# Recurrence layer with an int8-style product: the bias of the recurrence moved from a TensorE row to the split of the scan's result

**Profile.** The page is one execution under the profiler, slowest core; times in us unless marked ns, Lnnn a source line. Parts: engine busy times, 40 slices in busy tenths (PEclk is TensorE's granted clock), DMA queues, the critical chain, the costliest instruction groups (busy, mean ns, idle before and its releaser), DMA issues.

```text
span 1644.1 us, 29314 instructions; the slowest of 8 cores (1615.4 to 1644.1 us)
## 1 busy us (share of the span) xinstructions
PE 1603.7 (98%) x10296; PEld 1020.1 (62%) x10296; DVE 1099.0 (67%) x1666; ACT 758.3 (46%) x1248; POOL 654.0 (40%) x264
## 2 busy tenths in 40 slices
PE   6979999999999999999999999999999999999995
PEld 5645656666666656656666666665665666666652
DVE  6865665676666667667667666666766766766665
ACT  5453434444444444444444444444444444444445
POOL 5442242443443443444344344344344434434430
PEclk9978889999999999999999999999999999999997
DMA  9641212222222122222222222222222222222112
GB/s 299 188 103 59 71 52 84 65 78 84 66 79 87 62 90 78 73 76 78 84 65 78 84 65 78 86 64 90 78 71 78 78 83 66 78 84 65 39 45 71
DMA packets 107506, 135.60 MB, mean 82 GB/s; under 512 B 79712, under 2 KB 79712, under 8 KB 106976
## 3 DMA queue, kind: packets, MB, share of 16 engines
q1 hardware_dynamic: 107072, 133.72, 25.8%
q10 hardware_dynamic: 288, 0.01, 0.0%
HBM read 81.27 MB, written 33.55 MB: 70 GB/s over the span
## 4 chain that ended last, share of the span: by engine, by line
PE 92%; DVE 2%; ACT 2%; DMA 1%; issue 1%; POOL 1%; SPq 0%; DVEq 0%; ACTq 0%; POOLq 0%
PE psb L371 39%; PE psa L325 39%; PE psc L391 13%; DMA XT<-xT 1%; PE psc L343 1%; POOL xl L255 1%; DVE pool L489 0%; PE psa L391 0%; DMA qT<-qb 0%; DVE pool L483 0%; DVE stats L497 0%; POOL wbl L260 0%; ACT pool L713 0%; DVE pool L519 0%; DVE pool L443 0%
## 5 line engine op out<-in xcount | busy, mean ns | idle before, releaser
L284 POOL TENSOR_TENSOR hl<-gS,hh 128x1024 bf16<-128x1024 f32 x64 | 138.4, 2163 | 481.4 <-ACT hh L690 481.4
L255 POOL TENSOR_TENSOR xl<-XT,xh 128x1024 bf16<-128x1024 f32 x64 | 146.2, 2285 | 423.8 <-ACT xh L654 423.8
L465 DVE SCALAR_TENSOR_TENSOR pool<-psb,pool 128x512 f32<-128x512 f32 x128 | 88.3, 691 | 289.8 <-PE psb L371 289.5
L325 PE MATMUL psa<-xh,wbh 128*128 128x256 bf16 x2048 | 251.6, 277 | 11.1 <-ACT wbh L660 9.0
L325 PE MATMUL psa<-xl,wbh 128*128 128x256 bf16 x2048 | 248.5, 275 | 1.7 <-POOL xl L255 1.7
L325 PE MATMUL psa<-xh,wbl 128*128 128x256 bf16 x2048 | 249.3, 276 | 0.0
L371 PE MATMUL psb<-wch,hl 128*128 128x512 bf16 x1024 | 245.7, 383 | 0.0
L371 PE MATMUL psb<-wcl,hh 128*128 128x512 bf16 x1024 | 245.7, 383 | 0.0
L371 PE MATMUL psb<-wch,hh 128*128 128x512 bf16 x1024 | 245.7, 383 | 0.0
L471 DVE SCALAR_TENSOR_TENSOR stats<-stats,small 128x1 f32<-128x1 f32 x192 | 224.5, 1169 | 22.1 <-DVE stats L522 0.8
L391 PE MATMUL psc<-qrs,qT 128*128 128x512 bf16 x992 | 230.8, 387 | 6.5 <-DMA qT<-qb 6.5
(11 more groups left out here) (85 smaller groups left out, 1499.4 us busy)
## 6 DMA issues: line engine op xcount, KB each, us to landing
XT<-xT SPq DMA_DIRECT2D x64, 512.0 KB, 3.5
pool<-x SPq DMA_DIRECT2D x64, 512.0 KB, 4.4
y<-pool SPq DMA_DIRECT2D x64, 512.0 KB, 2.8
pool<-wcT SPq DMA_DIRECT2D x4, 1024.0 KB, 9.5
pool<-rhsT SPq DMA_DIRECT2D x7, 512.0 KB, 10.0
pool<-wbT SPq DMA_DIRECT2D x3, 1024.0 KB, 14.8
pool<-wbT SPq DMA_DIRECT2D x2, 512.0 KB, 6.9
qT<-qb SPq DMA_TRANSPOSE x64, 3.1
```

The costliest lines, as they stand in the source:

```text
L255: e.tensor_tensor(xl[c & 1][:, h * 1024:(h + 1) * 1024], XT[m % 2][:], xh[c & 1][:, h * 1024:(h + 1) * 1024], OP.subtract).then_inc(g_xl, 1)
L284: e.tensor_tensor(hl[c & 1][:, h * 1024:(h + 1) * 1024], gS[:, h * 1024:(h + 1) * 1024], hh[c & 1][:, h * 1024:(h + 1) * 1024], OP.subtrac ...
L325: ins = e.matmul(ps1[b][:, jo * CT:(jo + 1) * CT], wt[:, kk * D + j * 128: kk * D + (j + 1) * 128], xt[p][:, kk * CT:(kk + 1) * CT], start ...
L465: e.scalar_tensor_tensor(zh, ps2[h][:], 1.0, zh, OP.mult, OP.add, accum_out=sc(i, f"szn{h}")).then_inc(v_z, 1)
```

**Timings so far.**

| what | value |
|---|---|
| time, median of 3 runs | 1646.81 us (1645.15 to 1653.07) |
| profiled execution: its time | 1645.64 us |
| profiled execution: span of the slowest core | 1644.1 us |
| spans of cores 0 to 3 | 1642.5 to 1644.1 us, mean granted clock 0.973 to 0.975 |
| spans of cores 4 to 7 | 1615.4 to 1618.5 us, mean granted clock 0.992 or 0.993 |
| TensorE matmuls busy | 1603.7 us (98%) |
| VectorE busy | 1099.0 us (67%) |
| ScalarE busy | 758.3 us (46%) |
| GpSimd busy | 654.0 us (40%) |

**Computes.**

```python
# per core: x is [8192, 1024]; Wb, Wc, rhs are 1024 x 1024
lam    = sigmoid(log_lambda_raw)
x_b    = x @ Wb.T + bb
h_t    = lam * h_(t-1) + (1 - lam) * x_b_t        # scan over 8192 steps
a      = layernorm(h @ Wc.T + bc + x) * gamma + beta
n      = layernorm(x + a)
s_l    = max(|n|, row) / 127 ;  s_r = max(|rhs|, column) / 127
acc    = round(n / s_l) @ round(rhs / s_r)        # integers
y      = layernorm(n + acc * s_l * s_r)
```

**Change tried.**

`bias_row` and the row added to `bcr` are gone. bb/(1-lambda) (`bbc`, one value per partition and 128-column block) is added where `gS` is split: ScalarE writes the high part in four instructions of 128x256 instead of one of 128x1024, and the low part is made by VectorE in four instructions instead of by GpSimd in one. In the first passes of VectorE and ScalarE the work on rhs stands ahead of the first `z_evac`. `csr` is copied later in its pass, `scale_row` comes one group of `mm1` later, and at the end `q_round(NT - 1)` stands ahead of `mm3_evac(NT - 3, ps1)`.

```diff
@@ TensorE
-                def bias_row():
-                    e.wait_ge(v_bb, 2)
...
-                        ins.then_inc(p_bc, 1)
...
                 for s in range(-2, NT - 2):
                     c, h = (s + 2) // 2, s % 2
+                    mm1(c, 2 * h)
                     if s == 2:
                         scale_row()
-                    mm1(c, 2 * h)
                     mm1(c, 2 * h + 1)
                     if 0 <= s - 2:
                         mm3(s - 2, 0)
                         mm3(s - 2, 1)
-                    if s == 0:
-                        bias_row()
@@ VectorE
+                def h_lo(m):
+                    c, h = m // 2, m % 2
+                    if c >= 2:
+                        e.wait_ge(p_m2, 4 * c - 4)
+                    for j in range(4 * h, 4 * h + 4):
+                        e.wait_ge(a_hh, 8 * c + j + 1)
+                        e.scalar_tensor_tensor(hl[c & 1][:, j * CT:(j + 1) * CT], gS[:, j * CT:(j + 1) * CT],
+                                               bbc[:, j:j + 1], hh[c & 1][:, j * CT:(j + 1) * CT],
+                                               OP.add, OP.subtract).then_inc(v_hl, 1)
...
+                h_lo(0)
                 for k in range(2, NDT):
                     wc_lo(k)
+                h_lo(1)
+
+                scan(4)
+                rhs_max(0)
+                rhs_max(1)
+                scan(5)
+                rhs_max(2)
+                rhs_clip(0)
+                rhs_clip(1)
+                rhs_max(3)
+                rhs_clip(2)
+                for j in range(4, 8):
+                    rhs_max(j)
+                    rhs_clip(j - 1)
+                z_evac(0, 0)
+                z_evac(0, 1)
+                norm1_t(0)
+                rhs_clip(7)
+                norm1_r(0)
+                h_lo(2)
+                scan(6)
+                absmax(0)
+                scan(7)
+                q_round(0)
+                h_lo(3)
+                z_evac(1, 0)
+                for s in range(2, NT - 2):
                     i = s - 1
+                    z_evac(i, 1)
+                    norm1_t(i)
+                    norm1_r(i)
                     scan(2 * (s + 2))
+                    absmax(i)
+                    if s == 2:
...
+                            e.tensor_copy(csr[:, h * 512:(h + 1) * 512], ps3[h][:]).then_inc(v_csr, 1)
                     scan(2 * (s + 2) + 1)
+                    q_round(i)
+                    mm3_evac(s - 2)
+                    h_lo(s + 2)
                     z_evac(s, 0)
...
                 absmax(NT - 1)
+                q_round(NT - 1)
                 mm3_evac(NT - 3, ps1)
-                q_round(NT - 1)
@@ ScalarE
-                    e.copy(hh[c & 1][:, h * 1024:(h + 1) * 1024], gS[:, h * 1024:(h + 1) * 1024]).then_inc(a_hh, 1)
+                    for j in range(4 * h, 4 * h + 4):
+                        e.activation(hh[c & 1][:, j * CT:(j + 1) * CT], gS[:, j * CT:(j + 1) * CT], AF.Identity,
+                                     bias=bbc[:, j:j + 1], scale=1.0).then_inc(a_hh, 1)
@@ GpSimd
-                    if s + 2 < NH:
-                        h_lo(s + 2)
```

More of the change, by code:

```diff
@@ L115, in build_nc @@
             "g_iota v_id v_set a_lam v_om a_wh v_wl g_wl a_ch v_cl")
-        v_bb, p_bc, v_bc = sems("v_bb p_bc v_bc")
         v_mx, v_cs, a_rA, v_rc, a_rq, p_cs, v_csr = sems("v_mx v_cs a_rA v_rc a_rq p_cs v_csr")
         ld_rT = sems("ld_rT0 ld_rT1")
-        a_xh, g_xl, p_m1, v_scan, a_hh, g_hl = sems("a_xh g_xl p_m1 v_scan a_hh g_hl")
+        a_xh, g_xl, p_m1, v_scan, a_hh, v_hl = sems("a_xh g_xl p_m1 v_scan a_hh v_hl")
         g_xc, g_xb, p_m2, v_z, v_s1, v_t, a_s1, v_r1 = sems("g_xc g_xb p_m2 v_z v_s1 v_t a_s1 v_r1")
@@ L265, in x_rows @@
                     if i < 2:
-                        e.wait_ge(v_bc, 2)
+                        e.wait_ge(ld_bc, 16)
                         e.wait_ge(v_cl, 2)
@@ L277, in x_rows @@
                     e.tensor_tensor(X[i % 4], X[i % 4], bet[:], OP.add).then_inc(g_xb, 1)
[L279 to L285, removed]
                 x_lo(0)
@@ L364, in mm2 @@
                     if h == 0:
-                        e.wait_ge(a_hh, 2 * c + 2)
+                        e.wait_ge(a_hh, 8 * c + 8)
                     idx = 0
@@ L368, in mm2 @@
                         if t == 2 and h == 0:
-                            e.wait_ge(g_hl, 2 * c + 2)
+                            e.wait_ge(v_hl, 8 * c + 8)
                         for kk in range(NDT):
+                            if i == 0 and h == 0 and t == 0:
+                                e.wait_ge(a_ch, kk + 1)
+                            if i == 0 and h == 0 and t == 1:
+                                e.wait_ge(v_cl, kk + 1)
                             ins = e.matmul(ps2[h][:], ht[p][:, kk * CT + to: kk * CT + to + 128],
@@ L448, in scan @@
                     if c:
-                        e.wait_ge(a_hh, 2 * (c - 1) + g // 2 + 1)
-                        e.wait_ge(g_hl, 2 * (c - 1) + g // 2 + 1)
+                        e.wait_ge(a_hh, 8 * (c - 1) + 2 * g + 2)
+                        e.wait_ge(v_hl, 8 * (c - 1) + 2 * g + 2)
                         e.wait_ge(v_scan, 2 * (n - 4) + 2)
@@ L558, in _ @@
                 e.wait_ge(v_om, 5)
[L560 to L564, removed]
                 e.wait_ge(v_set, 11)
@@ L570, in _ @@
                     scan(2 + k)
+                h_lo(0)
                 for k in range(2, NDT):
                     wc_lo(k)
-                for s in range(0, NT - 2):
-                    i = s - 1
[L575 to L588, removed]
-                    scan(2 * (s + 2))
[L590 to L599, removed]
-                    scan(2 * (s + 2) + 1)
[L601 to L622, removed]
@@ new lines, in _ @@
+                h_lo(2)
[6 more added lines that the diff above has]
+                for s in range(2, NT - 2):
+                    i = s - 1
+                    z_evac(i, 1)
+                    norm1_t(i)
+                    norm1_r(i)
+                    scan(2 * (s + 2))
+                    absmax(i)
+                    if s == 2:
+                        e.wait_ge(p_cs, 1)
+                        e.wait_ge(a_rq, 2)
+                        for h in range(2):
+                            e.tensor_copy(csr[:, h * 512:(h + 1) * 512], ps3[h][:]).then_inc(v_csr, 1)
+                    scan(2 * (s + 2) + 1)
+                    q_round(i)
+                    mm3_evac(s - 2)
+                    h_lo(s + 2)
@@ L677, in rhs_q @@
                     e.wait_ge(v_rc, j + 1)
-                    if j < 2:
-                        e.wait_ge(p_bc, 2)
-                    else:
+                    if j >= 2:
                         e.wait_ge(ld_rT[j % 2], 16 * (j // 2))
@@ L757, in _ @@
                 rhs_A(2)
-                for s in range(0, NT - 2):
-                    i = s - 1
[L760 to L769, removed]
+                rhs_q(0)
+                rhs_q(1)
+                rhs_A(3)
+                x_hi(4)
+                rhs_q(2)
+                rhs_A(4)
+                rhs_q(3)
+                h_hi(2)
+                rhs_A(5)
+                rhs_q(4)
+                rhs_A(6)
+                rhs_q(5)
+                rhs_A(7)
+                rhs_q(6)
+                norm1(0)
+                rhs_q(7)
+                x_hi(5)
+                norm2(0)
+                scale_q(0)
+                h_hi(3)
+                for s in range(2, NT - 2):
+                    i = s - 1
+                    norm1(i)
                     if s + 4 < NH:
                         x_hi(s + 4)
[L772 to L785, removed]
+                    norm2(i)
+                    scale_q(i)
                     h_hi(s + 2)
[L787 to L790, removed]
+                    norm3(s - 2)
                 for i in range(NT - 3, NT):
```

**Outcome.** Run time went down by 1.7%.

The changed kernel took 1618.15 us (median of 4 runs, lowest 1617.30), beside 1645.98 us (4 runs) for the kernel before: a ratio of 0.9832, 95% interval [0.9809, 0.9854], or 27.8 us less. The forecast was 1633 us.

What follows compares the result with a forecast made beforehand. TensorE was taken to bound the loop, its pace unchanged; 10 to 14 us gained in the opening and 2 us at the end sum to 12 to 16 us, taken as 14, giving 1633 us, range 1604 to 1641 us.

Steps and rivals of the forecast that it cites:

- Its sum: Opening and end of the kernel: 10 to 14 us plus 2 us gained, 12 to 16 us, taken as 14.
- an earlier integer product: Opening, TensorE: first integer product at about 98 to 103 us instead of 112.65 us, 10 to 14 us gained.
- its other case: Opening's waits and clock: if shorter waits spare the granted clock of 0.81, the time falls to about 1606 us.
- The loop keeps its pace: Loop: TensorE bounds it, VectorE has 128 us to spare of 400 for the low part; pace unchanged.
- The eight maxima and seven clips delay the first evacuation to 74 to 80 us: Opening, VectorE: rhs work ahead of the first evacuation; second tile's product starts 0 to 4 us earlier.
- the first integer product starts at 98 to 103 us: Opening, behind the norms without rhs work between them: was 112.65 us, 10 to 14 us gained.
- The last rounding can start 2 us earlier: End: it starts when ScalarE is through, at 1622.84 us instead of 1624.88 us.
- The clock of 0.81 stays: After the opening's waits: clock still granted at 0.81, no gain counted; if spared, about 1606 us.
- The likeliest case: Whole kernel: 14 us gained in opening and end, 1633 us; chance 0.75 for faster by over 0.5%.
- VectorE delays the evacuation by 0.4 us in every pass: Loop: split instructions make TensorE wait 0.4 us in each of 62 passes, about 1658 us; chance of slower 0.07.

**Why the forecast of the size failed.**

The main cause of the measured 27.8 us is not the row but the clock: some 24 us of it. On the chip that measured them, the kernel before ran its TensorE at a granted clock of 0.81, on cores 0 to 3 of the profiled execution, from about 102 to 264 us. That is worth some 24 us: on the two further chips where it was frequent, its executions with this stretch took 1643.6 to 1647.5 us, those without it 1620.6 to 1621.8 us. The changed kernel has no such stretch. Where the kernel before had none either, the change gave 1618.45 against 1621.19 us, a ratio of 0.9982 [0.9971, 0.9992]: 3 us.

So two steps of the forecast failed, with opposite signs. Its sum counted 10 to 14 us for an earlier integer product, of which most did not come; and it put the clock at nothing, which gave 24 us. That 1618 us lies between the forecast 1633 us and the 1606 us of its other case is luck: neither case had both terms right.

The stretch hangs on one wait. In the kernel before, TensorE waits 4.42 us (core 3) for the last of the eight rhs maxima, ahead of the transposes of the rhs scales, restarts near 93 us at a clock of 0.50, reaches 1.00 at about 99 us and falls to 0.81 at about 103 us. With 24 unread matmuls put into that wait, and everything else kept, all three runs that count took 1620.4 to 1620.9 us, beside a kernel before with the stretch in six of seven. With the transposes of the scales moved one group later, which also takes the wait away, four runs took 1622.4 to 1623.9 us, beside ten of 13 with the stretch. The changed kernel reaches these transposes after the last maximum and does not wait there.

Point by point:

- *The loop keeps its pace, since TensorE is busy for 400 of 400 us and the low part is wanted almost a pass later.* Right: 400 of 400 us after. With the split alone moved the kernel took 1647.3 us, a ratio of 1.003 [0.9995, 1.0065].
- *The eight maxima and seven clips delay the first evacuation to 74 to 80 us, and the second tile's product starts 0 to 4 us earlier.* Right in the main: 77.69 us on the slowest core, and the product started at 71.4 to 78.6 us on the eight cores, where the kernel before had 76.3 to 80.0 us. On the slowest core 10.66 us of waiting stood where the row had been. With the row alone left out of the kernel before, two runs took 1621.5 and 1621.9 us, as the kernel before did without the stretch. Putting 48 unread matmuls of the row's shapes back into the changed kernel cost nothing: 1617.25 us.
- *Behind it the norms are free of rhs work, and the first integer product starts at 98 to 103 us, a gain of 10 to 14 us.* This is the step that failed in the sum. It started at 104.7 to 112.0 us, where the kernel before had 110.6 to 114.4 us. The forecast followed the product's transposed operand, and passed over another part of the same diff: the copy of the rhs scales had been moved behind the second tile's maximum. The product does not read this copy, but it is written to the PSUM bank (`ps3`) that the copy empties, and waits until that is done: 9.09 us on the slowest core, with a restart at half pace. With the copy and the transposes put back into their old places the product starts at 99.6 to 103.1 us, as forecast, and the kernel takes 1607.34 us, 14 us below the 1621.39 us of the kernel before on that chip. The 10 to 14 us were there to be had; the same change gave most of them back.
- *The last rounding can start 2 us earlier.* It did: 0.18 us behind ScalarE instead of 2.04 us. What that is worth was not measured by itself. The last product's wait for its operand was 7.71 us before, and 4.51 and 7.8 us in two profiles of the changed kernel.
- *The clock of 0.81 stays; if shorter waits spare it, the time is about 1606 us.* This is the step that decided the size. The likeliest case took the stretch for a fixed cost, and it went, some 24 us. The other case foresaw this, beside the sum and not in it; the time was 1618 us and not 1606 us for want of the 10 us above. Its condition was not met either: the changed kernel's waits of 10.66 and 9.09 us are longer than the 4.42 and 4.82 us before, and only the one ahead of the transposes is gone. Cores 4 to 7, 26 us earlier with the same instructions, were evidence in the profile that it was no fixed cost: what a change does for the cores that are held back is not what it does for the kernel.
- *VectorE delays the evacuation by 0.4 us in every pass, 1658 us.* Did not happen: in the changed kernel TensorE has no idle time between 310 and 710 us.

What stays open: why this restart sets the stretch off and others do not, and what else it takes: in single executions it comes on some cores and not on others. On cores 4 to 7 of the profiled execution of the kernel before the same restart was not followed by it, nor was the one near 78 us in the changed kernel, which comes out of a wait of 10.66 us at the same clock of 0.50. With the row left out and a wait of 14.41 us at the same place, two of four runs were free of it. Two of the chips showed the stretch in only one of 32 runs of the kernel before.

**What to carry to other kernels.**

Compare the cores before the instructions: where cores with the same program differ in span and granted clock, a change can move the time by the clock alone, and the cores that were not held back show what the order of the work is worth. Work taken off an engine is only gained if no other engine's chain ends at the same place; filling the suspected wait with work that nobody reads tests that in one run. And where a stage waits for several things, follow each of them through the diff, the small ones and the bank that it writes too: here a copy of 1.28 us that empties this bank, moved by 10 us with its transposes, cost 10.8 us.

**What the runs showed of the hardware.**

The granted clock took three levels. 1.00 (2.4 GHz) in the loop, 0.50 (1.2 GHz) after a wait of TensorE, and between these two 0.81, which is neither. The Trainium skill, "TensorE: Matmul & The Clock Gate", section "Seeing it yourself", describes a limiter on current that takes a whole die to 13/16 of its clock, 81.2%, and holds it there while the load lasts. The level agrees with the 0.81 here, and one execution of the changed kernel agrees with the rest: in 1923.83 us all four cores of one die had mean clocks of 0.81 or 0.82, the other four of 0.99. The stretch does not: between 310 and 710 us all eight cores were granted 1.00 with TensorE busy for 398 to 400 of 400 us, the stretch ended near 264 us on core 3 with TensorE busy throughout, and it came on pairs of neighbouring cores. In one run of the kernel before, the spans of cores 0 to 7 were 1618.8, 1615.1, 1643.3, 1643.1, 1619.4, 1616.8, 1641.2 and 1644.0 us.

VectorE took over the low parts, 82.0 us of work between 310 and 1500 us, and was still less busy: 259.9 instead of 271.9 us in the 400 us from 310 us on. Groups by line (busy us, mean ns), of the kernel before, core 3, and then of the changed kernel, core 4:

```profile
L471 DVE SCALAR_TENSOR_TENSOR stats<-stats,small 128x1 f32<-128x1 f32 x147 | 181.6, 1235 | 16.5 <-DVE stats L478 0.7 <-DVE stats L522 0.3
L519 DVE SCALAR_TENSOR_TENSOR pool<-pool 128x1024 f32<-128x1024 f32 x49 | 91.5, 1867 | 9.5 <-DVE pool L515 9.5
L273 POOL TENSOR_TENSOR pool<-pool,bcr 128x1024 f32<-128x1024 f32 x49 | 163.3, 3333 | 0.0
```

```profile
L454 DVE SCALAR_TENSOR_TENSOR stats<-stats,small 128x1 f32<-128x1 f32 x147 | 101.4, 690 | 16.4 <-DVE stats L475 0.5 <-DVE stats L505 0.3
L440 DVE SCALAR_TENSOR_TENSOR hl<-gS,small,hh 128x256 bf16<-128x256 f32 x196 | 82.0, 479 | 0.6 <-issue 0.6
L502 DVE SCALAR_TENSOR_TENSOR pool<-pool 128x1024 f32<-128x1024 f32 x49 | 60.0, 1225 | 9.2 <-DVE pool L498 9.2
L272 POOL TENSOR_TENSOR pool<-pool,bcr 128x1024 f32<-128x1024 f32 x49 | 115.2, 2350 | 0.0
```

The same instructions, unchanged in shape, fell from 1867 to 1225 ns and from 1235 to 690 ns on VectorE, and from 3333 to 2350 ns on GpSimd, once GpSimd had one instruction less in each tile; with the split alone moved they took 1225, 689 and 2353 ns. In one tile of the kernel before, GpSimd's low part ran from 703.04 to 705.17 us; VectorE's instruction of L519 began at 704.44 us and ended 1.08 us behind it, and GpSimd's next, begun at 705.13 us, ended 2.21 us behind that one. Each ends about its short duration after the other engine's instruction, as if it had waited for it. The other way round, four low parts that take 1.67 us together in the loop took 7.73 us in the opening, from 85.27 to 93.00 us, while GpSimd worked from 85.22 to 92.33 us. So the two engines lengthen each other's instructions. The Trainium skill, "VectorE: DVE Perf Modes", section "Two Vector instructions with no wait between them", notes a read interface to SBUF that VectorE shares with GpSimd; these rows would agree with it, but no run here shows that it is the cause.
